# Attention inside a four-layer graph network: who copies two of eight rows, where TensorE's products with V stand, and how ScalarE's row sums are spread

## The chip, the cores and the metric

The kernel runs on one core of one Trainium2 chip. The metric is device time in microseconds (us), the median of several executions of the whole program. TensorE is the matmul engine (PE in the profile, its weight loads PEld), VectorE is DVE, ScalarE is ACT, GpSimd is POOL, and SyncE (SP) issues every DMA of this kernel.

## What is computed

`x` is 16 x 1024 x 256 and `adj` 16 x 1024 x 1024, both float32. Four layers follow each other, each of the form x = layernorm(x + layer(x, adj)). The change is in layer 0, an attention with 8 heads of 32 features whose scores get an edge bias and a mask from `adj`:

```python
edge_bias = jnp.einsum('bij,h->bhij', edge, W_e[:, 0])          # edge = adj
scores = jnp.einsum('bhid,bhjd->bhij', q, k) / math.sqrt(HD) + edge_bias
scores = jnp.where(adj_mask[:, None], scores, -jnp.inf)          # adj_mask = adj
attn = jax.nn.softmax(scores, axis=-1)
out = jnp.einsum('bhij,bhjd->bhid', attn, v)
```

Layer 1 needs the row and column sums of `adj` (its degrees), and layers 1 to 3 multiply by `adj` itself; these are plain matmul stages that the change leaves as they are.

## The kernel before, in words

The 16 batches run one after the other. A batch begins with the attention and goes on with the matmul stages of the four layers. The engines meet through counting semaphores, and each engine's order is written out by hand: what stands behind a waiting instruction on the same engine waits with it.

The attention of a batch is 64 units: 8 blocks of 128 query rows (`t`) times 8 heads (`h`), unit n = 8t + h. A unit is a 128 x 1024 float32 matrix of scores. It passes these steps:

- GpSimd makes, once for each block t, a matrix `adj_sided` of 2 x 1024 columns, whose first half is `adj` with the missing edges lowered by 1e30 and whose second half is `adj` with them raised (`no_edge`, `below`, `above`, L475, L480, L485). A head with positive edge weight uses one half, a head with negative weight the other: `shift[h]` is a register with 0 or 1024. GpSimd then copies the right half into one of five row slots, `row[:, n % ROW_SLOTS, :]` (L497), when the transposes of the unit that had the slot are done. There are two `adj_sided` buffers.
- TensorE computes the scores, two matmuls of 512 columns (L1019), into one of two pairs of PSUM banks, when VectorE has finished with unit n - 2.
- VectorE adds scores and row into the row slot and keeps the extreme of each row (L774, one custom instruction of 1024 columns and a short read of the accumulator).
- ScalarE takes the exponential in place and sums it (L599).
- TensorE transposes the 128 x 1024 probabilities in eight 128 x 128 pieces (L1038), four to a PSUM bank. ScalarE moves the first bank of four to `pT` (L609), VectorE the second (L784).
- For four units together (a group, `G` = 4, one for each 32 partitions of the output), TensorE multiplies with V in two steps of 16 matmuls (L1055, `AV_STEPS`), then spreads the reciprocal row sums with four small matmuls (L1063). ScalarE and VectorE finish the group (L627, L790, L800).

The orders are loops over turns. In turn n TensorE does the scores of unit n, the transposes of unit n - 2 (`LAG`), and, in two of four turns, a step of the product with V. VectorE does L774 of unit n and then its copy of unit n - 2; ScalarE does the exponential of unit n - 1, then its copy of unit n - 2. The product with V of group g begins in turn 4g + 6, so it reads a `pT` whose last part is written for the transposes of turn 4g + 5. ScalarE also sums each block of `adj` over its columns for the degrees (L620), two halves of 512 columns one after the other in each eighth turn.

SP does little in the attention: for the blocks 4 to 7 it copies pieces of q into the stacked layout `qs` that the scores read (twelve DMAs of 64 KB, twice in a batch), and when the seventh block's rows are copied it loads x of this batch into `x0`, which shares its memory with one of the two `adj_sided` buffers.

## Time and profile before

| | |
|---|---|
| time, median of 3 runs | 5165.23 us (5161.57 to 5166.37) |
| the profiled execution | 5177.28 us, its span 5175.5 us |
| PE busy | 4887.0 us (94%) |
| PEld (weight loads) busy | 3969.6 us (77%) |
| DVE busy | 3264.6 us (63%) |
| ACT busy | 2766.9 us (53%) |
| POOL busy | 2639.4 us (51%) |
| mean granted TensorE clock | 0.974 of full speed |

A batch takes some 320 us, of which the attention's 64 units are less than half. The shares of VectorE, ScalarE and GpSimd over the whole span are means over the attention, where they work nearly all the time, and the matmul stages, where they have little to do. Matmuls are pipelined and the profile models their ends, so a TensorE that is busy is not a TensorE at its peak. In a timeline the starts of two instructions on one engine are what can be subtracted safely; durations of neighbours overlap a little.

### The profile page before, as it was taken

Reading aid. Unit: us, or ns where it says so; the run is one execution under the profiler, and the core shown is the slowest. Engines: PE = TensorE matmul, PEld = TensorE weight load, DVE = VectorE, ACT = ScalarE, POOL = GpSimd, SP = SyncE. Lnnn points to the kernel's source line nnn. Section 1 sums busy time; section 2 is a strip of 40 time slices with the busy share of each in tenths; the row PEclk is TensorE's granted clock in tenths of the full one; section 3 lists DMA queues with packets and bytes.
Section 4 is the critical chain, followed back from the end, with each engine's and each line's share of the span. In section 5 each row is a group of like instructions: output and inputs, shape, how many; then the busy total and the mean of one; then the engine's idle time right before and its main releaser. Section 6 shows DMA issues by size and latency. Waiting matters only on the chain.

```text
span 5175.5 us, 115859 instructions
## 1 busy us (share of the span) xinstructions
PE 4887.0 (94%) x43520; PEld 3969.6 (77%) x43520; DVE 3264.6 (63%) x6560; ACT 2766.9 (53%) x5634; POOL 2639.4 (51%) x2394
## 2 busy tenths in 40 slices
PE   7999999999999999999999999999999999999998
PEld 5777777877778777787777777777787777877777
DVE  5748467484764847658376583765838557385673
ACT  5728356283662826638265382753827547284471
POOL 6438174371843718447183471835618256292651
PEclk9999999999999999999999999999999999999999
DMA  4020030200302002021120201203011030110300
GB/s 115 20 78 22 9 91 18 78 22 15 85 18 78 22 22 78 18 78 30 30 62 18 82 27 39 54 18 84 24 43 50 18 84 24 51 48 10 84 16 9
DMA packets 165509, 229.47 MB, mean 44 GB/s; under 512 B 22576, under 2 KB 123696, under 8 KB 164912
## 3 DMA queue, kind: packets, MB, share of 16 engines
q1 hardware_dynamic: 164912, 221.61, 15.6%
q8 instruction: 363, 5.95, 0.5%
q14 instruction: 234, 1.92, 0.1%
HBM read 104.08 MB, written 16.78 MB: 23 GB/s over the span
## 4 chain that ended last, share of the span: by engine, by line
PE 75%; issue 11%; ACT 6%; DVE 4%; POOL 2%; DVEq 0%; ACTq 0%; POOLq 0%
PE psum L1038 12%; PE psum L1055 8%; PE psum L959 8%; PE psum L958 8%; PE psum L957 8%; PE psum L1019 6%; PE psum L1104 4%; PE psum L1193 4%; PE psum L977 4%; ACT row L599 2%; PE psum L985 2%; PE psum L965 2%; PE psum L1133 2%; PE psum L1119 2%; ACT xn L634 1%
## 5 line engine op out<-in xcount | busy, mean ns | idle before, releaser
L774 DVE CUSTOM_DVE_ANT_0 row<-psum,row,we_neg 128x1024 f32<-128x1024 f32 x1024 | 1303.4, 1275 | 275.1 <-issue 240.0
L599 ACT ACTIVATE row<-row,neg_max 128x1024 f32<-128x1024 f32 x1024 | 1175.3, 1148 | 263.6 <-DVE neg_max L774 245.3
L1038 PEld LDWEIGHTS psum<-ident,row 128*128 128x128 f32 x8192 | 955.3, 143 | 278.6 <-ACT row L599 144.5
L497 POOL COPY row<-adj_sided 128x1024 f32 x1024 | 1042.3, 1042 | 227.2 <-PE psum L1038 203.4
L1038 PE MATMUL psum<-ident,row 128*128 128x128 f32 x8192 | 1115.6, 280 | 39.9 <-ACT row L599 12.8
L441 POOL TENSOR_SCALAR var_e<-mv 128x4 f32<-128x4 f32 x128 | 24.9, 195 | 1653.9 <-DVE mv L812 1653.9
L1019 PE MATMUL psum<-ks,qs 96*128 96x512 f32 x2048 | 749.6, 449 | 60.6 <-DVE neg_max L774 38.6
L784 DVE COPY pT<-psum 128x512 f32<-128x512 f32 x1024 | 702.7, 686 | 36.7 <-PE psum L1038 36.2
L609 ACT ACTIVATE pT<-psum 128x512 f32<-128x512 f32 x1024 | 594.3, 580 | 74.7 <-PE psum L1038 72.3
L1055 PE MATMUL psum<-pT,v_sb 128*32 128x128 f32 x16384 | 553.4, 275 | 59.8 <-issue 58.6
L957 PE MATMUL psum<-z_lo,adjT_hi 128*128 128x256 f32 x2048 | 600.0, 293 | 0.0
L959 PE MATMUL psum<-z_hi,adjT_lo 128*128 128x256 f32 x2048 | 579.7, 283 | 0.0
L958 PE MATMUL psum<-z_hi,adjT_hi 128*128 128x256 f32 x2048 | 579.3, 283 | 0.0
L1055 PEld LDWEIGHTS psum<-pT,v_sb 128*32 128x32 f32 x16384 | 423.5, 109 | 156.1 <-issue 146.3
L475 POOL TENSOR_SCALAR adj_sided<-adj_n 128x1024 f32<-128x1024 f32 x128 | 466.7, 3646 | 15.4 <-issue 4.4
L1019 PEld LDWEIGHTS psum<-ks,qs 96*128 96x128 f32 x2048 | 316.1, 193 | 164.5 <-issue 96.7
L957 PEld LDWEIGHTS psum<-z_lo,adjT_hi 128*128 128x128 f32 x2048 | 392.7, 192 | 5.6 <-issue 3.8
L958 PEld LDWEIGHTS psum<-z_hi,adjT_hi 128*128 128x128 f32 x2048 | 392.5, 192 | 5.5 <-issue 3.8
L959 PEld LDWEIGHTS psum<-z_hi,adjT_lo 128*128 128x128 f32 x2048 | 392.3, 192 | 0.0
L545 POOL TENSOR_TENSOR cur<-cur,b_bc 128x256 f32<-128x256 f32 x128 | 89.8, 738 | 555.5 <-PE psum L1170 555.5
L485 POOL TENSOR_TENSOR adj_sided<-adj_n,adj_sided 128x1024 f32<-128x1024 f32 x128 | 304.7, 2381 | 1.3
L480 POOL TENSOR_TENSOR adj_sided<-adj_n,adj_sided 128x1024 f32<-128x1024 f32 x128 | 304.5, 2379 | 1.3
(124 smaller groups left out, 7405.5 us busy)
## 6 DMA issues: line engine op xcount, KB each, us to landing
adj_n<-in_adj_dram SPq DMA_DIRECT2D x64, 1024.0 KB, 7.3
x<-in_x_dram SPq DMA_DIRECT2D x32, 1024.0 KB, 5.5
ks<-k_hi SPq DMA_DIRECT2D x256, 128.0 KB, 2.5
qs<-q_hi SPq DMA_DIRECT2D x512, 64.0 KB, 2.0
ks<-k_lo SPq DMA_DIRECT2D x128, 128.0 KB, 2.5
qs<-q_lo SPq DMA_DIRECT2D x256, 64.0 KB, 2.0
out_dram<-y_out SPq DMA_DIRECT2D x32, 512.0 KB, 3.7
w_raw<-in_L_gnn_W_dram SPq DMA_DIRECT2D x1, 512.0 KB, 9.4
```

The costliest lines, as they stand in the source:

```text
L475: nc.gpsimd.tensor_scalar(adj_sided[t % 2][:, N:2 * N], adj_n[v][:, t, :], 0.0, -MASKED, ALU.is_equal, ALU.mult).then_inc(sided.sem, 1)
L497: nc.gpsimd.tensor_copy(row[:, n % ROW_SLOTS, :], adj_sided[t % 2][:, bass.ds(shift[h], N)])\
L599: nc.scalar.activation(row[:, u % ROW_SLOTS, :], row[:, u % ROW_SLOTS, :], ACT.Exp, scale=-1.0, bias=neg_max[:, u:u + 1], accum_out=row_su ...
L609: nc.scalar.activation(pT[:, u % PT_SLOTS, k % 2 * TPH:(k % 2 + 1) * TPH, :], pT_bank(k).rearrange("p (j i) -> p j i", j=TPH), ACT.Copy)\
L774: nc.vector.tensor_tensor_reduce(row[:, n % ROW_SLOTS, :], score_pair(n), row[:, n % ROW_SLOTS, :], we_neg[:, n % H:n % H + 1], 3e38, ALU. ...
L784: nc.vector.tensor_copy(pT[:, u % PT_SLOTS, k % 2 * TPH:(k % 2 + 1) * TPH, :], pT_bank(k).rearrange("p (j i) -> p j i", j=TPH))\
L957: nc.tensor.matmul(dst, lhs_hi, rhs_lo, start=start, stop=False)
L958: nc.tensor.matmul(dst, lhs_hi, rhs_hi, start=False, stop=False)
L959: return nc.tensor.matmul(dst, lhs_lo, rhs_hi, start=False, stop=stop)
L1019: last = nc.tensor.matmul(score_bank(n, half), qs[v][0:TERMS * HD, pair % 2, h, t % 2 * P:(t % 2 + 1) * P], ks[0:TERMS * HD, half, h, :], ...
L1038: last = nc.tensor.transpose(pT_bank(k)[:, i * P:(i + 1) * P], row[:, u % ROW_SLOTS, j * P:(j + 1) * P], ident)
L1055: nc.tensor.matmul(out_ps[HD * r:HD * (r + 1), :], v_sb[:, j, h * HD:(h + 1) * HD], pT[:, u % PT_SLOTS, j, :], start=j == 0, stop=j == NT - 1)
```

## The change

- **Rows by DMA.** The rows of heads 2 and 6 are no longer copied by GpSimd: SP issues one DMA of 128 x 1024 float32 (512 KB, SBUF to SBUF) for each, with the same register offset, when the block's `adj_sided` is complete and the slot is free. Each of the two heads has a semaphore of its own. The number of row slots goes from 5 to 7; the second `adj_sided` gets 8 KB of its own, for which the area reserved for dynamic DMA scratch is set to 1024 bytes (the last line of the diff).
- **SP's order.** The twelve q copies of blocks 4 to 7 are cut in two halves and stand behind the row DMAs of blocks 2 and 4.
- **TensorE's turn.** It becomes scores, product with V, transposes (before: scores, transposes, product with V), and the product with V of group g begins in turn 4g + 7 instead of 4g + 6. The finish of a group on ScalarE and VectorE moves one turn back with it.
- **Row sums of `adj`.** ScalarE does one half of 512 columns in each fourth turn instead of two in each eighth.

```diff
@@ -46,12 +46,15 @@
     GROUPS = UNITS // G
-    ROW_SLOTS = 5
+    ROW_SLOTS = 7
+    DMA_HEADS = (2, 6)
+    POOL_HEADS = H - len(DMA_HEADS)
     PT_SLOTS = 6
     AV_STEPS = ((0, 4), (4, 8))
     EARLY_ADJ = 3
     LAG = 2
-    OUT_LAG = LAG + G + len(AV_STEPS)
+    AV_LAG = LAG + G + 1
+    OUT_LAG = AV_LAG + len(AV_STEPS)
     TURNS = UNITS + LAG + EARLY_ADJ
@@ -149,7 +155,7 @@
-        adj_sided = [at(f"adj_sided{i}", o, [P, 2 * N], F32) for i, o in enumerate((x0_at, m + 44 * KB))]
+        adj_sided = [at(f"adj_sided{i}", o, [P, 2 * N], F32) for i, o in enumerate((x0_at, sided_at))]
         v_sb = at("v_sb", m + 52 * KB, [P, NT, D], F32)
@@ -202,6 +208,10 @@
+        def pool_rows(n):
+            return n // H * POOL_HEADS + sum(h not in DMA_HEADS for h in range(n % H))
         def moves(who, k):
@@ -239,7 +250,8 @@
         v_dve = tally("v_dve", 2)
-        bias_done = tally("bias_done", UNITS)
+        bias_done = tally("bias_done", NT * POOL_HEADS)
+        row_in = [tally(f"row_in{i}", 16 * NT) for i in range(2)]
         sided = tally("sided", 3 * NT)
@@ -364,12 +376,26 @@
             def batch(b, v, has_next):
-                for pair in range(2, NP):
-                    sp.wait_ge(scores.sem, scores.at(b, 2 * H * (pair - 1)))
-                    stack_q(b, v, pair)
-                sp.wait_ge(bias_done.sem, bias_done.at(b, H * (NT - 1)))
+                for t in range(NT):
+                    sp.wait_ge(sided.sem, sided.at(b, 3 * t + 3))
+                    sp.sem_inc(sp_passed)
+                    for i, h in enumerate(DMA_HEADS):
+                        n = H * t + h
+                        if n >= ROW_SLOTS:
+                            sp.wait_ge(pT_ps.sem, pT_ps.at(b, 2 * (n - ROW_SLOTS) + 2))
+                        sp.sem_inc(sp_passed)
+                        sp.dma_start(row[:, n % ROW_SLOTS, :], adj_sided[t % 2][:, bass.ds(shift[i], N)])\
+                            .then_inc(row_in[i].sem, 16)
+                        if t in (2, 4):
+                            pair = t // 2 + 1
+                            sp.wait_ge(scores.sem, scores.at(b, 2 * H * (pair - 1)))
+                            stack_q(b, v, pair, (2 * i, 2 * i + 1))
+                sp.wait_ge(bias_done.sem, bias_done.at(b, POOL_HEADS * (NT - 1)))
+                sp.sem_inc(sp_passed)
+                sp.wait_ge(row_in[1].sem, row_in[1].at(b, 16 * (NT - 1)))
+                sp.sem_inc(sp_passed)
                 load_x(b)
@@ -470,7 +499,8 @@
-                    pool.wait_ge(bias_done.sem, bias_done.at(b, H * (t - 1)))
+                    pool.wait_ge(bias_done.sem, bias_done.at(b, POOL_HEADS * (t - 1)))
+                    pool.wait_ge(row_in[1].sem, row_in[1].at(b, 16 * (t - 1)))
                 pool.sem_inc(pool_passed)
@@ -490,12 +520,13 @@
                         pool.wait_ge(sided.sem, sided.at(b, 3 * t + 3))
-                    if n >= ROW_SLOTS:
-                        pool.wait_ge(pT_ps.sem, pT_ps.at(b, 2 * (n - ROW_SLOTS) + 2))
-                    pool.sem_inc(pool_passed)
-                    nc.gpsimd.tensor_copy(row[:, n % ROW_SLOTS, :], adj_sided[t % 2][:, bass.ds(shift[h], N)])\
-                        .then_inc(bias_done.sem, 1)
+                    if h not in DMA_HEADS:
+                        if n >= ROW_SLOTS:
+                            pool.wait_ge(pT_ps.sem, pT_ps.at(b, 2 * (n - ROW_SLOTS) + 2))
+                        pool.sem_inc(pool_passed)
+                        nc.gpsimd.tensor_copy(row[:, n % ROW_SLOTS, :], adj_sided[t % 2][:, bass.ds(shift[h], N)])\
+                            .then_inc(bias_done.sem, 1)
                     if h % 2 == 1 and h < H - 1 and t + 1 < NT:
@@ -609,16 +640,15 @@
                                     .then_inc(pT_act.sem, 1)
-                    if n % H == H - 2 and n < UNITS:
-                        t = n // H
-                        if t % 2 == 0:
+                    if n % TPH == 2 and n < UNITS:
+                        t, half = n // H, n % H // TPH
+                        if t % 2 == 0 and half == 0:
                             act.wait_ge(adj_in[t // 2].sem, adj_in[t // 2].at(b, 16))
-                        for half in range(NH):
-                            if t >= 1 or half == 1:
-                                act.wait_ge(din_done.sem, din_done.at(b, NH * t + half))
-                            nc.scalar.activation(dropped, adj_n[v][:, t, half * HALF:(half + 1) * HALF], ACT.Copy,
-                                                 accum_out=d_part[:, 0, t, half:half + 1]).then_inc(din_done.sem, 1)
+                        if t >= 1 or half == 1:
+                            act.wait_ge(din_done.sem, din_done.at(b, NH * t + half))
+                        nc.scalar.activation(dropped, adj_n[v][:, t, half * HALF:(half + 1) * HALF], ACT.Copy,
+                                             accum_out=d_part[:, 0, t, half:half + 1]).then_inc(din_done.sem, 1)
                     if 0 <= n - UNITS - LAG < EARLY_ADJ:
@@ -768,7 +798,11 @@
-                        dve.wait_ge(bias_done.sem, bias_done.at(b, n + 1))
+                        if n % H in DMA_HEADS:
+                            i = DMA_HEADS.index(n % H)
+                            dve.wait_ge(row_in[i].sem, row_in[i].at(b, 16 * (n // H + 1)))
+                        else:
+                            dve.wait_ge(bias_done.sem, bias_done.at(b, pool_rows(n + 1)))
                         dve.wait_ge(scores.sem, scores.at(b, n + 1))
@@ -1024,23 +1058,7 @@
                         pe.wait_ge(v_dve.sem, v_dve.at(b, 2))
-                    if LAG <= n < UNITS + LAG:
-                        u = n - LAG
-                        pe.wait_ge(probs.sem, probs.at(b, u + 1))
-                        for k in (2 * u, 2 * u + 1):
-                            if k >= 3 and moved_by("A", k - 3):
-                                pe.wait_ge(pT_act.sem, pT_act.at(b, moves("A", k - 2)))
-                            if k >= 3 and moved_by("D", k - 3):
-                                pe.wait_ge(pT_dve.sem, pT_dve.at(b, moves("D", k - 2)))
-                            for i in range(TPH):
-                                j = k % 2 * TPH + i
-                                last = nc.tensor.transpose(pT_bank(k)[:, i * P:(i + 1) * P],
-                                                           row[:, u % ROW_SLOTS, j * P:(j + 1) * P], ident)
-                            last.then_inc(pT_ps.sem, 1)
-                    if 0 <= n - UNITS - LAG < EARLY_ADJ:
-                        transpose_adj(n - UNITS - LAG)
-                    g, step = (n - LAG - G) // G, (n - LAG) % G
+                    g, step = (n - AV_LAG) // G, (n - AV_LAG) % G
                     if 0 <= g < GROUPS and step < len(AV_STEPS):
@@ -1064,7 +1082,22 @@
                         last.then_inc(av.sem, 1)
+                    if LAG <= n < UNITS + LAG:
+                        u = n - LAG
+                        pe.wait_ge(probs.sem, probs.at(b, u + 1))
+                        for k in (2 * u, 2 * u + 1):
+                            if k >= 3 and moved_by("A", k - 3):
+                                pe.wait_ge(pT_act.sem, pT_act.at(b, moves("A", k - 2)))
+                            if k >= 3 and moved_by("D", k - 3):
+                                pe.wait_ge(pT_dve.sem, pT_dve.at(b, moves("D", k - 2)))
+                            for i in range(TPH):
+                                j = k % 2 * TPH + i
+                                last = nc.tensor.transpose(pT_bank(k)[:, i * P:(i + 1) * P],
+                                                           row[:, u % ROW_SLOTS, j * P:(j + 1) * P], ident)
+                            last.then_inc(pT_ps.sem, 1)
+                    if 0 <= n - UNITS - LAG < EARLY_ADJ:
+                        transpose_adj(n - UNITS - LAG)
@@ -1228,7 +1261,7 @@
-    nc = _bacc.Bacc("TRN2", target_bir_lowering=False, num_devices=1)
+    nc = _bacc.Bacc("TRN2", target_bir_lowering=False, num_devices=1, dynamic_dma_scratch_size=1024)
     arrays, args = {}, []
```

What stands on TensorE before, in the steady part of an attention (x16 is sixteen matmuls as the code has them; `REGISTER_ALU` sets the value of a wait). The rows are two turns with a step of the product with V (L1055) and two without:

```order
L1019 MATMUL psum<-ks,qs_103 128x512 x2
L1038 MATMUL psum<-ident,row 128x128 x8
L1055 MATMUL psum<-pT,v_sb 32x128 x16
L1060 REGISTER_ALU
L1063 MATMUL psum<-ident,row_inv 32x128 x4
L1014 REGISTER_ALU
L1019 MATMUL psum<-ks,qs_103 128x512 x2
L1038 MATMUL psum<-ident,row 128x128 x8
L1014 REGISTER_ALU
L1019 MATMUL psum<-ks,qs_103 128x512 x2
L1038 MATMUL psum<-ident,row 128x128 x8
L1014 REGISTER_ALU
L1019 MATMUL psum<-ks,qs_103 128x512 x2
L1038 MATMUL psum<-ident,row 128x128 x8
L1055 MATMUL psum<-pT,v_sb 32x128 x16
```

And what stands there in the changed kernel, whose lines are L1053 for the scores, L1073 for the product with V, L1081 for the reciprocals and L1096 for the transposes:

```order
L1053 MATMUL psum<-ks,qs_103 128x512 x2
L1073 MATMUL psum<-pT,v_sb 32x128 x16
L1096 MATMUL psum<-ident,row 128x128 x8
L1048 REGISTER_ALU
L1053 MATMUL psum<-ks,qs_103 128x512 x2
L1073 MATMUL psum<-pT,v_sb 32x128 x16
L1078 REGISTER_ALU
L1081 MATMUL psum<-ident,row_inv 32x128 x4
L1096 MATMUL psum<-ident,row 128x128 x8
L1048 REGISTER_ALU
L1053 MATMUL psum<-ks,qs_103 128x512 x2
L1096 MATMUL psum<-ident,row 128x128 x8
```

In a turn with a product the sixteen matmuls now stand between the scores and the transposes of that turn.

GpSimd in the first block of an attention before; `adj_sided_113` and `adj_sided_114` are the two buffers, and the block's eight copies stand among the three steps that make the next block's `adj_sided`:

```order
L497 COPY row<-adj_sided_113 128x1024
L497 ISA
L497 COPY row<-adj_sided_113 128x1024
L475 TENSOR_SCALAR adj_sided_114<-adj_n_105 128x1024
L497 ISA
L497 COPY row<-adj_sided_113 128x1024
L497 ISA
L497 COPY row<-adj_sided_113 128x1024
L479 REGISTER_ALU
L480 TENSOR_TENSOR adj_sided_114<-adj_n_105,adj_sided_114 128x1024
```

The same place in the changed kernel:

```order
L528 COPY row<-adj_sided_113 128x1024
L528 ISA
L528 COPY row<-adj_sided_113 128x1024
L505 TENSOR_SCALAR adj_sided_114<-adj_n_105 128x1024
L528 ISA
L528 COPY row<-adj_sided_113 128x1024
L509 REGISTER_ALU
L510 TENSOR_TENSOR adj_sided_114<-adj_n_105,adj_sided_114 128x1024
L528 ISA
```

The third copy (head 2) is gone from between the first step and the second; head 6's is gone likewise further down.

SP in the changed kernel, from the second block's rows to the first half of the q copies for blocks 4 and 5. Before, none of the rows of L387 was there and the q copies stood behind one wait of their own:

```order
L387 DMA row<-adj_sided_114 128x1024
L385 REGISTER_ALU
L387 REGISTER_ALU
L387 DMA row<-adj_sided_114 128x1024
L380 REGISTER_ALU
L385 REGISTER_ALU
L387 DMA row<-adj_sided_113 128x1024
L392 ISA
L370 DMA qs_103<-q_hi_95 32x2x256 x2
L370 DMA qs_103<-q_lo_97 32x2x256
L370 DMA qs_103<-q_hi_95 32x2x256 x2
L370 DMA qs_103<-q_lo_97 32x2x256
L385 REGISTER_ALU
L387 DMA row<-adj_sided_113 128x1024
```

Each `row` DMA has a wait for its slot ahead of it, and the second one of block 2 (row L387 behind L385) is queued behind six q copies.

## Rows read from the trace of the kernel before

**Rows 1.** Windows: length, busy us of PE, PEld, DVE, ACT, POOL; clock, DMA, GB/s

```profile
407.10:415.80 8.70, 8.35 (x115) 6.68 (x114) 7.66 (x14) 8.10 (x16) 8.64 (x6) 1.00 0.42 93
415.80:424.50 8.70, 8.35 (x115) 6.68 (x113) 7.66 (x14) 7.33 (x16) 7.77 (x7) 1.00 0.01 2
```

**Rows 2.** Timeline of TensorE, one group: start, us, idle before

```profile
423.65 0.73 PE L1019 MATMUL psum<-ks,qs 96*128 96x512 f32 x2
424.22 1.04 PE L1038 MATMUL psum<-ident,row 128*128 128x128 f32 x8
425.19 1.08 PE L1055 MATMUL psum<-pT,v_sb 128*32 128x128 f32 x32
426.08 0.40 PE L1063 MATMUL psum<-ident,row_inv 128*32 128x128 f32 x8
426.42 0.73 PE L1019 MATMUL psum<-ks,qs 96*128 96x512 f32 x2
426.98 1.04 PE L1038 MATMUL psum<-ident,row 128*128 128x128 f32 x8
427.78 0.71 PE L1019 MATMUL psum<-ks,qs 96*128 96x512 f32 x2
428.33 1.04 PE L1038 MATMUL psum<-ident,row 128*128 128x128 f32 x8
429.12 0.71 PE L1019 MATMUL psum<-ks,qs 96*128 96x512 f32 x2
429.95 1.14 PE L1038 MATMUL psum<-ident,row 128*128 128x128 f32 x8
431.32 1.08 PE L1055 MATMUL psum<-pT,v_sb 128*32 128x128 f32 x32 [0.23 <-issue]
432.33 0.50 PE L1019 MATMUL psum<-ks,qs 96*128 96x512 f32 x1
```

**Rows 3.** Timeline of VectorE in the same group

```profile
427.32 1.28 DVE L774 CUSTOM_DVE_ANT_0 row<-psum,row,we_neg 128x1024 f32<-128x1024 f32 x1 [0.87 <-issue]
...
428.53 0.69 DVE L784 COPY pT<-psum 128x512 f32<-128x512 f32 x1
429.13 0.28 DVE L800 TENSOR_TENSOR oT<-psum,r_bc 128x128 f32<-128x128 f32 x1
429.33 1.28 DVE L774 CUSTOM_DVE_ANT_0 row<-psum,row,we_neg 128x1024 f32<-128x1024 f32 x1
...
430.53 0.69 DVE L784 COPY pT<-psum 128x512 f32<-128x512 f32 x1
...
431.22 1.26 DVE L774 CUSTOM_DVE_ANT_0 row<-psum,row,we_neg 128x1024 f32<-128x1024 f32 x1
```

**Rows 4.** Timeline of ScalarE in the same group: the exponential

```profile
428.65 1.15 ACT L599 ACTIVATE row<-row,neg_max 128x1024 f32<-128x1024 f32 x1 [0.20 <-DVE neg_max L774]
```

**Rows 5.** Waits over the span: us in total, times, longest

```profile
PE psum L1055 <- issue: 58.6, 240, 0.5
```

**Rows 6.** Timeline of TensorE, last group of a batch

```profile
516.62 0.64 PE L1055 MATMUL psum<-pT,v_sb 128*32 128x128 f32 x16 [0.40 <-issue]
```

**Rows 7.** The page's costliest groups, GpSimd: busy, mean ns, idle before

```profile
L497 POOL COPY row<-adj_sided 128x1024 f32 x1024 | 1042.3, 1042 | 227.2 <-PE psum L1038 203.4
L475 POOL TENSOR_SCALAR adj_sided<-adj_n 128x1024 f32<-128x1024 f32 x128 | 466.7, 3646 | 15.4 <-issue 4.4
L485 POOL TENSOR_TENSOR adj_sided<-adj_n,adj_sided 128x1024 f32<-128x1024 f32 x128 | 304.7, 2381 | 1.3
```

**Rows 8.** DMA issues: size of each, median us from issue to landing

```profile
adj_n<-in_adj_dram SPq DMA_DIRECT2D x64, 1024.0 KB, 7.3
ks<-k_hi SPq DMA_DIRECT2D x256, 128.0 KB, 2.5
out_dram<-y_out SPq DMA_DIRECT2D x32, 512.0 KB, 3.7
w<-in_L_gnn_W_dram SPq DMA_DIRECT2D x1, 512.0 KB, 10.2
```

More of the change, by code:

```diff
@@ L127, in gnn_stack_kernel @@
         x0 = sb("x0", [P, NT, D])
+        sided_at = place[0]
+        place[0] += 8 * KB
         region = [place[0] + 32 * KB * i for i in range(3)]
@@ L223, in gnn_stack_kernel @@
         dve_passed = sem("dve_passed")
+        sp_passed = sem("sp_passed")
         w1_hi_done = sem("w1_hi_done")
@@ L351, in stack_k, with stack_q @@
                             .then_inc(k_stacked.sem, 16)
-            def stack_q(b, v, pair):
+            def stack_q(b, v, pair, quarters=range(G)):
                 cols = slice(2 * P * pair, 2 * P * (pair + 1))
-                for r in range(G):
+                for r in quarters:
                     for part, src in enumerate((q_hi[v], q_hi[v], q_lo[v])):
@@ L410, in _ @@
                 stack_q(0, 0, pair)
+            sp.wait_ge(we_steps, 9)
+            shift = [nc.sync.value_load(side[0:1, h:h + 1], min_val=0, max_val=N) for h in DMA_HEADS]
             with sp.Fori(0, B - 2, 2) as b:
@@ L462, in _ @@
             pool.wait_ge(we_steps, 9)
-            shift = [nc.gpsimd.value_load(side[0:1, h:h + 1], min_val=0, max_val=N) for h in range(H)]
+            shift = [nc.gpsimd.value_load(side[0:1, h:h + 1], min_val=0, max_val=N) if h not in DMA_HEADS else None
+                     for h in range(H)]
             def no_edge(b, v, t):
```

## The prediction

> **What bounds the kernel now.** The page says that TensorE is nearly always busy, so I asked first where it still loses time that this change can reach. The change touches only the attention. There I read the windows, one of the length of a group of four units each: the clock is granted in full, PE is busy 8.35 of 8.70 us, DVE 7.66, ACT 8.10 and 7.33 in turn (mean 7.72), POOL 8.64 and 7.77 (mean 8.20) [rows 1]. No engine is full, and three are close. When nobody is full, a loop of waits sets the period, so next came the timelines of one group.
>
> TensorE's scores start at 423.65 and, one group later, at 432.33: a period of 8.68 us [rows 2]. The starts give each step's length. Scores to transposes is 0.57, 0.56 and 0.55 us in three turns and 0.83 in the fourth (429.12 to 429.95). Transposes to scores is 0.80 and 0.79. Transposes to the product with V is 0.97 in one turn (424.22 to 425.19) and 1.37 in the other (429.95 to 431.32). The first half of the product takes 1.01 to the next scores, the second 0.89, the reciprocals 0.34 [rows 2]. So TensorE waits in two places of a group: 0.27 us ahead of the transposes of the fourth turn, 0.40 ahead of the first half of the product.
>
> VectorE shows who is late. It waits 0.87 us for scores, starts L774 at 427.32, copies at 428.53, finishes the group before at 429.13, starts L774 again at 429.33 and copies from 430.53 on, 0.69 us long, to 431.22 [rows 3]. The product starts at 431.32 [rows 2]: it reads what this copy writes. The loop is closed: product 1.01, scores 0.57, transposes 0.97, second half 0.89, reciprocals 0.34, scores to L774 0.90 (426.42 to 427.32), VectorE 3.90 to the end of that copy, and 0.10 to the product: 8.68, the period. It is in all batches: 240 waits of the product, 16 batches by 15 groups [rows 5]. GpSimd, ScalarE and the DMAs are not in this loop. A DMA share of 0.42 beside 0.01 leaves PE and DVE at the same figures [rows 1].
>
> **The change part by part.**
>
> *TensorE's turn.* The product now comes one turn later, so the copy that it reads is two turns old, and the loop is cut. It stands between scores and transposes, which gives the exponential that the transposes wait for another 1.2 us in these turns. What is left is TensorE's own work. It has as many instructions as before. The order of neighbours changes: the product follows scores, not transposes. After transposes, the product costs 0.97 - 0.79 = 0.18 us more than scores would [rows 2]; after scores no row shows it. I bound it from both sides: 0, and 0.40, if nothing of it overlaps the scores (the product then starts after their modelled end, 0.73 from their start, and after the 0.23 us of idle that stands ahead of L1055 where it had to wait [rows 2]; 0.96 less the 0.56 of transposes). I take 0.18, since it is the same step from full-width matmuls to 32-column ones. The turns are then:
> - product, first half: 0.56 + 0.18 + 1.01 + 0.79 = 2.54 us
> - second half and reciprocals: 0.56 + 0.18 + 0.89 + 0.34 + 0.79 = 2.76
> - two plain turns of 0.56 + 0.79 = 1.35: 2.70
>
> The sum is 8.00 us.
>
> The Trainium skill, page "TensorEngine Tiling (Array Packing)", section Key Properties, says that a change of the tiling mode drains TensorE. The rows agree with an exposed 0.18 us at such a change. By this rule the number of drains, four in a group, stays as it is, and the sum too; where the drain of a 512-column matmul is longer than that of a transpose, the first rival has the price.
>
> *Does the rest keep up with 8.00?* I set the turns against VectorE, time 0 at the scores of the first-half turn: scores start at 0, 2.54, 5.30 and 6.65, transposes at 1.75, 4.51, 5.86 and 7.21. VectorE needs 1.81 us for L774 and a copy (427.32 to 428.53 and 0.60 more), 0.29 more once in a group [rows 3]. A copy must wait for the transposes' end, at most 1.14 us after their start [rows 2]. That puts L774 at 2.12, 3.93, 6.21 and 8.02 and leaves VectorE about 0.4 us idle ahead of the third. The transposes of a unit can start 2.63 us after its L774 (427.32 to 428.65 to 429.95) [rows 2 to 4]: at 8.84, 10.65, 12.75 and 14.56, where TensorE comes to them at 9.75, 12.51, 13.86 and 15.21. The smallest slack is 0.65 us. ScalarE has 7.72 us of work in a period [rows 1], under 8.00.
>
> *Rows by DMA.* GpSimd has 8.20 us in a period by the windows [rows 1]; by mean durations, eight copies of 1.042, one step of 3.646 and two of 2.381, half of 16.74, it is 8.37 [rows 7]. Left as it is it would become the bound, at 8.20 to 8.37. Two of eight copies less take 1.04 from a period: 7.16 to 7.33, hidden behind TensorE. So this part is worth nothing against 8.68 and some 0.3 us against what would be next. The DMAs cost if they are late. A row of head 2 or 6 needs its slot, free when the transposes of unit n - 7 end (5.86 + 1.10 = 6.96), and is read at 16.02: 9.06 us. The nearest rows: 128 KB within SBUF 2.5 us, 512 KB to memory 3.7, 1 MB in a burst 7.3 [rows 8]. I take 4. SP has nothing else then but six q copies between two rows. Only a 512 KB load in the start's pile of loads, 10.2, is longer [rows 8].
>
> The Trainium skill, page "DMA: Bandwidth & Descriptors", section Anatomy of one DMA, fits a DMA with 2.0 us plus bytes over 436e3; its estimate for 512 KB would be 3.2 us, which would not change the sum either.
>
> *Row sums spread.* The same work; in the loop before ScalarE has no part, and both kinds of window have PE and DVE at the same figures though ACT differs by 0.77 [rows 1]. I cost it at 0; its cover is the slack of 0.65. *Seven slots* and SP's order: 0, for the same reasons.
>
> *Sum.* 8.68 - 8.00 = 0.68 us, 15 times a batch [rows 5], is 10.2. The last group of a batch, after its last unit, waits 0.40 for the same copy [rows 6]: gone too. 10.6 us by 16 batches is 170 us. From the profiled 5177.3 us that leaves 5007; the median of before lies 12 us below its profiled execution, so I forecast 4996 us.
>
> **The rivals.**
>
> *A dearer step from scores to the product.* With 0.40 for 0.18 in two turns the period is 8.44; 0.24 by 15 and 0.40 are 4.0 us, by 16 64: 5101 us. For it: no row has this order. Against it: the step back costs little too, 1.01 from the first half to scores beside 0.89 from the second half to the equally narrow reciprocals [rows 2], so the change of width seems to cost 0.1 to 0.2 whatever stands before it. Chance 10 in 100.
>
> *The wait of the transposes stays.* If VectorE and ScalarE, both within 0.4 us of the period, fall back so far that transposes go on waiting 0.27 us, the period is 8.27 (GpSimd unrelieved would give about the same); 0.41 by 15 and 0.40, by 16, are 105: 5060 us. The slack of 0.65 speaks against it, the thin margins for it. Chance 14 in 100.
>
> *The DMAs land late (slower).* If a row takes L us, L774 waits for it, and the slot of the DMA two groups on is freed 5.8 us after (2.10 to the next L774, 2.63 to its transposes, 1.10 for them). Two periods are L + 5.8. At 10.2 that is 8.00, still nothing; from 11.5 on it is slower than before. At 13 us the period is 9.4: 0.74 by 15 by 16, less 6, are 171 us: 5336 us. Rows of the same size land in 3.7; what speaks for it is only that 512 KB within SBUF, at an address from a register, stands in no row. Chance 6 in 100.
>
> *Nothing changes.* If the wait of 0.40 moved to another wait of the same length, for instance of VectorE for scores that now come behind product and transposes, the time would be 5165. The table above has VectorE wait there, but only 0.4 of the 0.87 us and more that it waits now. Chance 5 in 100.
>
> **How the numbers follow.** The forecast, 8.0 us within 0.1, has 60 in 100, and its own range is 4965 to 5035. The first two rivals have 24 in 100 together, and lie between that and 5101. Slower has 8, the DMAs' 6 and 2 for what I don't see. No change has 5. The other 3 are below 4965: a step that costs nothing gives 7.64 by TensorE (8.00 less twice 0.18), where VectorE's 7.66 and ScalarE's 7.72 bind: 0.96 by 15 and 0.40, by 16, are 237, 4928 us. The range, 4950 to 5085, holds the forecast, the second rival, about half of the first and the near part of the faster cases, some 81 in 100; it leaves out the first rival's far end, no change and slower. A measurement of this kernel can tell about 0.2% from no change, 10 us. Faster by more than that 0.87, within it 0.05, slower 0.08.
>
> **What would show it.** In the changed kernel's timeline a group should be 8.0 us from scores to scores, with PE starts at the distances above; the waits of the product (58.6 us, 240 times) should be gone, and PE idle little. The windows should show POOL near 7.2. `row` DMAs should land in about 4 us, and no L774 should wait for one. The forecast is wrong if scores to product is well over 0.74 us, if transposes still wait for exponentials, or if L774 has DMAs as its releaser.

## The result, and the profile after

The changed kernel takes 4995.19 us (median of 4 runs, 4994.82 to 4997.91). Beside it the kernel before took 5165.8 us (5161.57 to 5173.74, 4 runs). The ratio is 0.9669, with a 95% interval of 0.9652 to 0.9686: 3.3% faster, 171 us. The forecast was 4996 us.

The windows of the changed kernel, of the length that a group has now (length, then busy us of PE, PEld, DVE, ACT and POOL, clock, DMA share, GB/s):

```profile
402.00:409.90 7.90, 7.90 (x114) 6.51 (x113) 7.58 (x15) 7.49 (x17) 7.37 (x6) 1.00 0.42 121
409.90:417.80 7.90, 7.90 (x114) 6.51 (x113) 7.58 (x15) 7.49 (x17) 7.69 (x4) 1.00 0.18 68
```

Where [rows 1] had PE at 8.35 of 8.70, it is now at 7.90 of 7.90: no idle is left on it. VectorE and ScalarE stay 0.3 to 0.4 us under, GpSimd (7.37 and 7.69) 0.2 to 0.5. The timeline of TensorE over a group (start, us, what):

```profile
412.22 0.71 PE L1053 MATMUL psum<-ks,qs 96*128 96x512 f32 x2
412.87 1.08 PE L1073 MATMUL psum<-pT,v_sb 128*32 128x128 f32 x32
413.88 1.09 PE L1096 MATMUL psum<-ident,row 128*128 128x128 f32 x8
414.72 0.71 PE L1053 MATMUL psum<-ks,qs 96*128 96x512 f32 x2
415.37 1.08 PE L1073 MATMUL psum<-pT,v_sb 128*32 128x128 f32 x32
416.26 0.40 PE L1081 MATMUL psum<-ident,row_inv 128*32 128x128 f32 x8
416.60 1.09 PE L1096 MATMUL psum<-ident,row 128*128 128x128 f32 x8
417.44 0.71 PE L1053 MATMUL psum<-ks,qs 96*128 96x512 f32 x2
417.99 1.04 PE L1096 MATMUL psum<-ident,row 128*128 128x128 f32 x8
418.78 0.71 PE L1053 MATMUL psum<-ks,qs 96*128 96x512 f32 x2
419.33 1.04 PE L1096 MATMUL psum<-ident,row 128*128 128x128 f32 x8
```

The next scores start at 420.12, 7.90 us after the first. No row has an idle time in brackets; the two waits of [rows 2] are gone. Scores to product is 0.65 us, where the prediction had 0.74; transposes behind a product take 0.84 to the next scores (413.88 to 414.72, 416.60 to 417.44), where it had 0.79. Two times minus 0.09 and two times plus 0.05 make 0.08 of the 0.1 us between 8.00 and 7.90; the plain turns, 1.34 for 1.35, make the rest.

The page's DMA issues give the row DMAs (KB, median us to landing):

```profile
row<-adj_sided SPq DMA_DIRECT2D x256, 512.0 KB, 3.2
```

**Where the 183 us between the two profiled executions are** (spans 5175.5 and 4992.9). They are read from the timelines: an attention goes from the start of a batch's first L774 (L808 after) to the end of its last one, the first projection behind it is L1074 (L1107 after), and the later stages are taken by their starts:

| stretch | before | after | difference |
|---|---|---|---|
| attention, mean of batches 1 to 15 | 136.38 us | 125.03 | -11.35 by 15 = -170.2 |
| attention, batch 0 | 136.08 | 132.43 | -3.7 |
| end of attention to the first projection, all batches | 117.1 | 113.2 | -4.0 |
| matmul stages of layers 1 to 3, all batches | 2448 | 2441 | -7.3 |
| scores ready to the first L774, and the stage ahead of it | 142.0 | 146.5 | +4.5 |
| before the first L774 of all | 57.1 | 55.1 | -2.0 |

Batch 0 gains least. Its third L808 waits for a row DMA (VectorE's timeline of the changed kernel, then SP's):

```profile
65.57 1.28 DVE L808 CUSTOM_DVE_ANT_0 row<-psum,row,we_neg 128x1024 f32<-128x1024 f32 x1 [7.94 <-DMA row<-adj_sided]
```

```profile
59.34 0.60 SPq L370 DMA_DIRECT2D qs<-q_lo  x1
62.25 26.63 SPq L387 DMA_DIRECT2D row<-adj_sided  x5
```

The DMA is issued at 62.25, behind the last of 24 q copies (59.34), and lands at 65.5: the engine that was to bring the row was busy issuing something else. In eight further batches the same row is 1.0 to 1.1 us late, in a ninth 0.9. In all, L808 waits for a row in ten places, each in the first block of a batch.

At the end of each batch's attention TensorE still waits, but for another (its timeline, changed kernel):

```profile
498.34 1.08 PE L1073 MATMUL psum<-pT,v_sb 128*32 128x128 f32 x32 [0.41 <-DVE oT L834]
```

In [rows 6] the last product waited 0.40 us for a copy. Now it waits 0.41 for L834, VectorE's finish of the group before, which must leave the bank.

At the six jumps of the program's loop over batches (ahead of batches 2, 4 and so on to 12) the first L808 waits for nothing that the profile shows, and longer than before:

```profile
679.93 1.28 DVE L808 CUSTOM_DVE_ANT_0 row<-psum,row,we_neg 128x1024 f32<-128x1024 f32 x1 [3.86 <-issue]
```

In the kernel before, the first L774 of this batch starts at 695.81 after 2.56 us of such a wait. The six waits are 2.6 to 2.8 us there and 3.8 to 4.0 in the changed kernel.

### The profile page after: what moved, and what is told of

The parts are those of the page before. It is cut to its first block, busy times and chain, and to the rows that moved or that the text cites. A ratio compares the mean times of both kernels' runs of the same rounds, so it can differ in the third digit from the quotient of the medians.

```text
span 4992.9 us, 116935 instructions
## 1 busy us (share of the span) xinstructions
PE 4771.5 (96%) x43520; PEld 3923.6 (79%) x43520; DVE 3244.1 (65%) x6560; ACT 2720.9 (54%) x5634; POOL 2386.7 (48%) x2138
## 4 chain that ended last, share of the span: by engine, by line
PE 88%; DVE 4%; ACT 3%; issue 2%; POOL 2%; SPq 1%; DMA 0%; DVEq 0%; POOLq 0%; ACTq 0%
PE psum L1096 20%; PE psum L1073 10%; PE psum L1053 9%; PE psum L993 8%; PE psum L992 8%; PE psum L991 8%; PE psum L1226 4%; PE psum L1011 4%; PE psum L1137 4%; PE psum L1166 2%; PE psum L1152 2%; PE psum L999 2%; ACT xn L664 1%; ACT adjT_hi L622 1%; POOL rstd L475 1%
## 5 line engine op out<-in xcount | busy, mean ns | idle before, releaser
L808 DVE CUSTOM_DVE_ANT_0 row<-psum,row,we_neg 128x1024 f32<-128x1024 f32 x1024 | 1306.4, 1277 | 62.4 <-issue 23.4
L1096 PE MATMUL psum<-ident,row 128*128 128x128 f32 x8192 | 1112.5, 280 | 8.6 <-ACT row L630 5.7
L1096 PEld LDWEIGHTS psum<-ident,row 128*128 128x128 f32 x8192 | 939.2, 143 | 189.6 <-issue 113.8
L528 POOL COPY row<-adj_sided 128x1024 f32 x768 | 786.3, 1045 | 241.6 <-PE psum L1096 220.8
L1053 PE MATMUL psum<-ks,qs 96*128 96x512 f32 x2048 | 737.9, 443 | 69.9 <-DVE neg_max L808 47.4
L1073 PEld LDWEIGHTS psum<-pT,v_sb 128*32 128x32 f32 x16384 | 416.7, 109 | 187.0 <-issue 187.0
L1073 PE MATMUL psum<-pT,v_sb 128*32 128x128 f32 x16384 | 553.6, 276 | 8.8 <-DVE oT L834 8.8
L1053 PEld LDWEIGHTS psum<-ks,qs 96*128 96x128 f32 x2048 | 317.4, 194 | 82.0 <-DVE neg_max L808 54.9
```

The source lines that it names most:

```text
L528: nc.gpsimd.tensor_copy(row[:, n % ROW_SLOTS, :], adj_sided[t % 2][:, bass.ds(shift[h], N)])\
L808: nc.vector.tensor_tensor_reduce(row[:, n % ROW_SLOTS, :], score_pair(n), row[:, n % ROW_SLOTS, :], we_neg[:, n % H:n % H + 1], 3e38, ALU. ...
L1053: last = nc.tensor.matmul(score_bank(n, half), qs[v][0:TERMS * HD, pair % 2, h, t % 2 * P:(t % 2 + 1) * P], ks[0:TERMS * HD, half, h, :], ...
L1073: nc.tensor.matmul(out_ps[HD * r:HD * (r + 1), :], v_sb[:, j, h * HD:(h + 1) * HD], pT[:, u % PT_SLOTS, j, :], start=j == 0, stop=j == NT - 1)
L1096: last = nc.tensor.transpose(pT_bank(k)[:, i * P:(i + 1) * P], row[:, u % ROW_SLOTS, j * P:(j + 1) * P], ident)
```

## The experiments

All are edits of the kernel before or of the changed kernel, timed beside the kernel before on the same chip.

**e1: TensorE's order alone.** The kernel before with the moved block and the lag, nothing else (a name in brackets stands for a whole block of code):

```diff
-    OUT_LAG = LAG + G + len(AV_STEPS)
+    AV_LAG = LAG + G + 1
+    OUT_LAG = AV_LAG + len(AV_STEPS)
-                    (transposes)
-                    g, step = (n - LAG - G) // G, (n - LAG) % G
-                    (product)
+                    g, step = (n - AV_LAG) // G, (n - AV_LAG) % G
+                    (product)
+                    (transposes)
```

> The kernel before with TensorE's new turn alone (product with V between scores and transposes, one turn later); all rows still copied by GpSimd into five slots, row sums in pairs. If the loop through VectorE's copy was the limit and GpSimd stands next, the group goes from 8.68 to 8.2-8.37 us and the time to 5070 us (5055 to 5085), with GpSimd without idle time in the attention. Rival: the order alone gives everything, the group is 7.9 us as in the changed kernel and the time is 4985 us; then the DMAs for the rows did nothing.

Measured: 5037.37 us, ratio 0.9739 (0.9723 to 0.9755), 135 us faster. So the order alone brings four fifths of the gain. The group's length, from TensorE's timeline of this run:

```profile
437.10 0.72 PE L1020 MATMUL psum<-ks,qs 96*128 96x512 f32 x2
...
445.53 0.71 PE L1020 MATMUL psum<-ks,qs 96*128 96x512 f32 x2
...
453.54 0.71 PE L1020 MATMUL psum<-ks,qs 96*128 96x512 f32 x2
```

Two groups take 16.44 us, 8.22 each, and VectorE waits for GpSimd (its timeline):

```profile
435.18 1.28 DVE L775 CUSTOM_DVE_ANT_0 row<-psum,row,we_neg 128x1024 f32<-128x1024 f32 x1 [0.23 <-POOL row L498]
...
439.51 1.28 DVE L775 CUSTOM_DVE_ANT_0 row<-psum,row,we_neg 128x1024 f32<-128x1024 f32 x1 [0.63 <-POOL row L498]
```

GpSimd is next in line, as forecast, and at the 8.20 us that its windows gave rather than the 8.37 of its mean durations. But 5037 lies 18 us under my range, and the attention is 128.1 us, only 3 longer than in the changed kernel, not 0.3 by 15. By the starts of L775 in batch 1 the first six groups take 7.3 to 8.2 us, the next eight 8.5 and 7.9 in turn, and the last 7.5: GpSimd has a lead at the start and no `adj_sided` to make in the last block, so it sets the length in part of a batch only.

**e2: the lag alone.**

```diff
-                    g, step = (n - LAG - G) // G, (n - LAG) % G
+                    g, step = (n - AV_LAG) // G, (n - AV_LAG) % G
```

> The kernel before with the product with V one turn later, but still behind the transposes. It reads copies that are a turn old, so if that wait was all, the group falls to about 8.1 us and the time to 5030 us. My theory of the order says no: pT has six slots, the copies of the unit six later wait for the group's last product, and that product now stands behind the transposes that they copy, so both copying engines wait in order; the group is 8.7 to 8.8 us and the time 5165 to 5195 us.

Measured: 5204.9 us, ratio 1.0067 (1.005 to 1.0083), slower, 10 us above my range. TensorE's scores are 8.90 us apart, and the copy waits for the reciprocals (L1064), the end of a group's products (PE, then DVE):

```profile
438.10 0.73 PE L1020 MATMUL psum<-ks,qs 96*128 96x512 f32 x2
...
447.00 0.50 PE L1020 MATMUL psum<-ks,qs 96*128 96x512 f32 x1
```

```profile
441.08 0.69 DVE L785 COPY pT<-psum 128x512 f32<-128x512 f32 x1 [0.79 <-PE psum L1064]
```

**e11: the place alone**, in the changed kernel, the product between scores and transposes but in its old turn:

```diff
-    AV_LAG = LAG + G + 1
+    AV_LAG = LAG + G
```

> The changed kernel with the product with V between scores and transposes, but not one turn later (group g from turn 4g + 6). It then reads copies of transposes that TensorE issued just ahead of the scores, so TensorE stands and waits for VectorE's L774 and copy, at least 0.9 us and by the same kind of table as in the prediction 1.6 to 1.7 us in each group: 9.3 to 9.6 us a group, 5330 to 5400 us. Rival: the place between scores and transposes is what counts and the lag is of little weight, under 5100 us.

Measured: 5388.57 us, ratio 1.0424 (1.0407 to 1.044). The wait stands where it was said to (TensorE's timeline):

```profile
444.54 1.08 PE L1073 MATMUL psum<-pT,v_sb 128*32 128x128 f32 x32 [1.50 <-DVE pT L818]
```

Each half of the edit alone loses, 33 us (e2) or over 200 (e11, with the rest of the change in place); together they gain. The lag frees the product from a fresh copy; the place keeps the six slots of `pT` from running out.

**e3: the DMAs alone**, the changed kernel with TensorE's old block and lag and the paired row sums.

```diff
-    AV_LAG = LAG + G + 1
+    AV_LAG = LAG + G
-    (product), (transposes)
+    (transposes), (product)
-                    if n % TPH == 2 and n < UNITS:
+                    if n % H == H - 2 and n < UNITS:      (both halves, as before)
```

> The changed kernel with TensorE's old turn and lag and the row sums in pairs: rows of heads 2 and 6 by DMA, seven slots, SP's new order. Theory: GpSimd is not in the loop, the group stays 8.68 us, the time is that of before plus what the DMAs cost at the first batch (8 us) and at the loop's jumps (up to 7 us): 5165 to 5182 us. Rival: GpSimd was part of the limit, and the group gets shorter by 0.1 us or more, 5140 us or less.

Measured: 5177.33 us, ratio 1.0008 (0.9997 to 1.0019): no difference. TensorE's 240 waits are there as in [rows 5] (waits: us in total, times, longest; in this kernel L1090 is the product with V and L1073 the transposes):

```profile
PE psum L1090 <- issue: 59.8, 240, 0.5
POOL row L528 <- PE psum L1073: 382.3, 242, 10.7
```

GpSimd waits 382 us for slots beside 203 in [rows 7]: its work got less and it only waits more.

**e4: the changed kernel without the spread row sums.** ScalarE does them again as two halves in each eighth turn.

```diff
-                    if n % TPH == 2 and n < UNITS:
+                    if n % H == H - 2 and n < UNITS:
+                        for half in range(NH):
```

> The changed kernel with the row sums of adj in pairs again, two halves in each eighth turn. Theory: the slack of 0.65 us covers it or nearly so, the group is 7.90 to 7.95 us and the time 4995 to 5010 us. Rival: a 1.4 us block on ScalarE delays exponentials until TensorE waits, the group of these turns is 8.1 us or more, 5020 us or more.

Measured: 5013.1 us (5010.32 to 5015.53), ratio 0.9694 (0.9678 to 0.9711), some 18 us more than the changed kernel in medians, 13 by the ratios to the kernel before (0.9694 less 0.9669). That is 3 us above my range. The group keeps its length nearly: by the starts of L809 it is 7.90 and 7.96 us in turn in batch 1, and the attention is 125.5 us in the mean beside 125.0, so my theory holds there. What I had left out is the last block: its paired sums stand at unit 62, and delay the last exponentials (TensorE's timeline):

```profile
497.30 1.14 PE L1097 MATMUL psum<-ident,row 128*128 128x128 f32 x8 [0.43 <-ACT row L630]
...
499.65 1.08 PE L1074 MATMUL psum<-pT,v_sb 128*32 128x128 f32 x32 [0.78 <-DVE oT L835]
```

From the last L809 to the first projection it is 7.73 us in a batch, 7.07 in the changed kernel: 0.66 by 16 is 10 us; the attentions' 0.4 by 16 are 7. Together they are 17; the two profiled executions, which are 15 apart, have 2.6 less in the rest of the batches.

**e8, e9: how late may a row DMA be?** Each waits for the transposes of 2, or 4, units later:

```diff
-                            sp.wait_ge(pT_ps.sem, pT_ps.at(b, 2 * (n - ROW_SLOTS) + 2))
+                            sp.wait_ge(pT_ps.sem, pT_ps.at(b, 2 * (n - ROW_SLOTS + LATE) + 2))
```

> The changed kernel with each row DMA held until the transposes of two units later (n - 5 instead of n - 7), with seven slots still. By my table 9.06 us lie between the slot's release and the row's use, now 5.1 us, and a DMA lands in 3.2 us. Theory: hidden as before, the group stays 7.90 us, 4995 to 5000 us. Rival: less slack than I worked out, L774 waits for row DMAs in each group and the time is 5020 us or more.

> The changed kernel with each row DMA held until the transposes of unit n - 3. The row is then released about 1.1 us before it is read and lands in 3.2 us. By my loop (row lands, 2.1 us to the next unit's L774, 2.63 to its transposes, 1.1 for them, 3.2 for the DMA) a group takes 9.0 us: 1.1 by 240 is 260 us more, 5250 us (5220 to 5290), and L774 waits for row DMAs in each group. Rival: VectorE's other work hides most of it and the time stays under 5100 us.

Measured: 4996.23 us with 2 (ratio 0.9657, 0.9641 to 0.9674), 5327.78 us with 4 (1.0303, 1.0281 to 1.0326). So 5.1 us of the 9 are enough and about 1 is not (these times are estimates from the prediction's table). The size with 4 was off by 78 us, and 38 above its range. VectorE's and SP's timelines show why:

```profile
444.05 1.28 DVE L809 CUSTOM_DVE_ANT_0 row<-psum,row,we_neg 128x1024 f32<-128x1024 f32 x1 [1.69 <-DMA row<-adj_sided]
...
453.70 1.28 DVE L809 CUSTOM_DVE_ANT_0 row<-psum,row,we_neg 128x1024 f32<-128x1024 f32 x1 [2.08 <-DMA row<-adj_sided]
```

```profile
440.56 0.55 SPq L388 DMA_DIRECT2D row<-adj_sided  x1
...
449.83 0.55 SPq L388 DMA_DIRECT2D row<-adj_sided  x1
```

This group is 9.65 us; the 333 us over the changed kernel make 9.3 by 240 groups. The loop is the one I wrote down, but here the DMAs take 3.5 and 3.9 us from issue to use, not 3.2, and L809 waits for row DMAs 234 times, 421 us in all.

**e10: five slots** instead of seven (`ROW_SLOTS = 5`).

> The changed kernel with five row slots instead of seven. Rows by DMA and by GpSimd are released two units later; the DMA has 5.1 us for its 3.2, and GpSimd, at 7.2 us of work in 7.9, had five slots before. Theory: no change, 4995 to 5000 us. Rival: GpSimd's longer steps for the next block need the two slots more now that the turns are shorter, VectorE waits for GpSimd's rows, 5010 us or more.

Measured: 4996.33 us, ratio 0.9663 (0.9648 to 0.9678). The two slots more, and the memory for them, are worth nothing here.

**e5: the q copies behind the first rows.** In the changed kernel the q copies of blocks 2 and 3 are issued in the batch's own beginning:

```diff
+                    if t == 0:
+                        stack_q(b, v, 1)          (behind block 0's row DMAs)
-                    stack_q(b + 1, 1 - v, 1)
-            for pair in range(2):
-                stack_q(0, 0, pair)
+            stack_q(0, 0, 0)
```

> The changed kernel with the twelve q copies for blocks 2 and 3 issued behind the row DMAs of block 0 in every batch, not ahead of them. The first batch's attention was 132.4 us beside 125.0 of the others, and VectorE waited 7.9 us for the row DMA, which stood on SP behind 24 q copies. Theory: about 7 us of that come back in the first batch and nothing elsewhere, 4988 us (4984 to 4992). Rival: the wait only moves (q needed, or the DMA is slow for another reason), 4995 us.

Measured: 4987.08 us (4978.27 to 5009.23), ratio 0.9647 (0.9624 to 0.967); the interval overlaps that of the changed kernel. Inside the profile the theory is right for its batch: batch 0's attention is 125.6 us, 6.8 less. It is wrong for the rest. The other attentions are 125.2 us in the mean, 0.2 more each (the batches 1 to 3, which have 125.6 to 125.8, are above it). And the waits at the six jumps are 2.7 to 3.2 us, 5.6 less in all. Its five executions spread from 4978 us at a mean clock of 0.980 to 5009 at 0.970, so that the median says little about some microseconds.

**e6, e7: the first row DMAs held back**, without and with the edit of e5:

```diff
+                    if t == 0:
+                        sp.wait_ge(logits.sem, logits.at(b, 1))
```

> The changed kernel with the first row DMAs of a batch held until VectorE has done its first L774. Where the loop jumps back (before batches 2, 4, ...) VectorE waits for something that the profile does not name, 2.6 us before and 3.9 us after the change, while instruction packets are read by the same DMA engines, whose share is 97% there now and 51% before. Theory: the row DMAs delay the instruction reads; held back, the wait falls back to about 2.6 us, 7 jumps by 1.2 us are 8 us, but the row of unit 2 is then 1 to 2 us late in each of 16 batches, 16 to 30 us: 5000 to 5020 us in all, with the wait at the jump shorter. Rival: the longer wait has nothing to do with these DMAs and stays at 3.9 us.

> Both edits of the two runs before. Theory: their effects add, the first batch loses its 7.9 us wait, the rest is as with the held rows alone, so 6 to 8 us under that run. Rival: with the rows held the q copies stand behind a later DMA and the first batch gains nothing.

Measured: 4999.84 us (ratio 0.9664, 0.9649 to 0.9678) and 4996.45 us (0.9658, 0.9643 to 0.9672). e6 is at the lower end of its range; e7 is 3.4 us under it in medians, not 6 to 8, though the first batch's attention gets 6.2 us shorter and the profiled executions differ by 7.3. The unnamed waits ahead of L808 (waits: total, times, longest) in the changed kernel and then in e6:

```profile
DVE row L808 <- issue: 23.4, 7, 4.0
...
DVE row L808 <- DMA row<-adj_sided: 17.5, 10, 7.9
```

```profile
DVE row L810 <- issue: 17.5, 6, 3.1
DVE row L810 <- DMA row<-adj_sided: 41.3, 16, 8.0
```

With held rows the waits at the jumps are 2.6 to 3.1 us, near the 2.6 to 2.8 of the kernel before; the hold costs what it was said to cost, 41.3 us of waits for rows where the changed kernel has 17.5 (the last line of each). By queue, in the wait at the first jump (packets, MB, share of 16 engines), of the changed kernel from 676.1 to 679.9 and then of e6 from 677.4 to 680.2:

```profile
q1 hardware_dynamic: 345, 1.06, 72.8%
q14 instruction: 2, 0.02, 1.0%
```

```profile
q1 hardware_dynamic: 64, 0.06, 6.3%
q14 instruction: 2, 0.02, 1.9%
```

In the changed kernel the row DMAs are under way during this wait, and instruction packets pass beside them. e3, which has TensorE's old order, has the long waits too (3.8 to 4.1 us, queue q1 at 69.3% in the first), and e1, which has no row DMA, the short ones (2.5 to 2.8, q1 at 3.8%). e5 has short ones without a hold: there the first row DMA is issued 0.65 us before L808 starts (676.12 and 676.77), in the changed kernel 5.1 us before (674.82 and 679.93). So the wait is longer where rows are on the queues during it, with one exception: e4's third jump waits 2.9 us with q1 at 97.9%. That it is a wait for instruction reads is not proved, since no row names the release.

**e12: heads 3 and 6 by DMA, with the edit of e5** (`DMA_HEADS = (3, 6)`).

> The changed kernel with the q copies of blocks 2 and 3 behind block 0's row DMAs, and heads 3 and 6 by DMA instead of 2 and 6. In the changed kernel nine batches wait 1.08 us for the row of unit 2, and with the q copies moved 16 of them 0.9 us; the row of unit 3 is needed a turn later. Theory: 8 to 14 us under the run with heads 2 and 6 and q copies moved, 4973 to 4981 us, unless more drops of the clock take it back. Rival: GpSimd's row of unit 2, behind its 3.65 us step, is now the late one and nothing is gained.

Measured: 4992.92 us (4988.73 to 5000.24), ratio 0.9659 (0.9644 to 0.9673): no gain, where 4973 to 4981 us were expected. No L808 waits for a row any more, and yet batch 1's attention is 125.78 us, as long as e5's 125.76. VectorE in e12, and TensorE ahead of it:

```profile
370.59 1.28 DVE L808 CUSTOM_DVE_ANT_0 row<-psum,row,we_neg 128x1024 f32<-128x1024 f32 x1 [0.31 <-PE psum L1053]
```

```profile
367.61 1.94 PE L1096 MATMUL psum<-ident,row 128*128 128x128 f32 x8 [0.57 <-ACT row L630]
369.20 1.20 PE L1053 MATMUL psum<-ks,qs 96*128 96x512 f32 x2
370.20 1.91 PE L1096 MATMUL psum<-ident,row 128*128 128x128 f32 x8
```

Transposes take 1.94 us where they take 1.04 in the steady part: from 367.6 to 372.0 us the granted clock is 0.50, the lower of TensorE's two levels (1.2 GHz); TensorE had been idle for 1.86 us ahead of the third scores (366.24). e5 has the same idle time and transposes of 1.94 us in this place, with the row 1.08 us late. So TensorE's slow units seem to hide the row's lateness, and with it its removal; no run takes them away. Of the kernels made, none is clearly faster than the changed one.

## Why the prediction was right, point by point

- **The loop.** Right. Cutting it (e1) gave 135 us with GpSimd and DMAs as they were; leaving it (e3) gave nothing with their relief. e2 and e11 show that the edit needs both its halves. The prediction named the lag's effect, and did not say that the six `pT` slots make the new place necessary (e2's 240 waits of the copies for L1064 show it).
- **The period.** 8.00 forecast, 7.90 measured. The term was the exposed step from scores to the product, taken as 0.18 us; it is 0.10 (0.65 less 0.55), partly paid back by 0.05 more behind each product. The dear end, 0.40, is excluded. The page "TensorEngine Tiling (Array Packing)" of the Trainium skill, section Key Properties, has a drain at each mode change; the rows agree with 0.1 to 0.2 us exposed at the change to the narrow matmuls, and no longer behind 512 columns than behind 128. That this step is the drain, no row shows.
- **Does the rest keep up.** Right: PE has no idle time in the steady part, and VectorE is at 7.58 of 7.90. POOL was to be near 7.2 and is at 7.37 and 7.69, still under the period.
- **GpSimd as the next bound.** Right in kind (e1: 8.22 us a group); mis-sized in effect. The DMAs are worth 24 us (5037 in e1 to 5013 in e4), not 0.3 by 240: the attentions of the batches 1 to 15 are 40 us shorter in all, and batch 0 loses 6 of them again and the jumps some 7.
- **The row DMA's time.** 4 us taken, 3.2 measured, hidden down to a slack of 5.1 (e8). The page "DMA: Bandwidth & Descriptors" of the Trainium skill, section Anatomy of one DMA, has the fit that the prediction quotes for DMAs that GpSimd issues. These are SP's, and their median meets its estimate of 3.2 us. No L774 was to wait for a row: in the steady part none does, but ten in the first blocks do, a sign of being wrong that the prediction had named.
- **Row sums, 0.** Wrong: 13 to 18 us (e4), 10 of them in the last units of each batch, which the steady group doesn't show, and the rest by 0.06 us in every second group.
- **SP's order, 0.** Wrong by 7.7 us, once, which batch 0 gains less than the others, for a wait of 7.9: the prediction looked at the steady state and not at batch 0, where 24 q copies stand ahead of the first row.
- **The last group, 0.40.** The wait changed its cause and kept its size (0.41). What the stretch gained, 0.25 us in a batch, is less.
- **The sum.** It said 170 us from one profiled execution to the other, and these differ by 183. The period that I had too long gives 0.1 by 240, 24 us more. Against it stand batch 0 (7.7), the stretch ahead of the first L774 (4.5), the end of each attention (0.25 gained for 0.40, 2.4) and the attentions of the batches 1 to 15, which gain 11.35 us each and not 0.78 by 15 (5.3): 4 us are left. The matmul stages (7.3) and the start (2.0) make the 13. Between the medians these 13 are missing, since the profiled execution of the kernel before lies 12 us above its median. That the terms left out met the period's 24 us, and the forecast the median to 1 us, is chance.

The clock's part: the mean granted clock is 0.974 before and 0.978 after (span and clock, the two kernels):

```profile
core 0: 5175.5 us, clock 0.974
```

```profile
core 0: 4992.9 us, clock 0.978
```

(1 - 0.974) by 5175.5 is 135 us, (1 - 0.978) by 4992.9 is 110. Up to 25 us of difference thus lie in where the stretches at the lower level fall. The stages behind the attention, whose code is the same, got 7.3 us shorter, and the clock goes with it: from the first projection to the first matmul of layer 1 (L1104, after L1137) seven of the batches 0 to 14 take 19.0 to 20.0 us in the kernel before, at a granted clock of 0.87 to 0.99; the other eight, and all of the changed kernel, take 18.9 us at 1.00.

## What to carry to other kernels

When no engine is full, look for the loop: subtract starts on each engine until the pieces add up to the period, and change the piece that closes it. Then ask which engine or buffer closes the next loop: here GpSimd at 8.2 us, and the six `pT` slots, which made half of the edit worse than none. Price the first and the last turn of a loop on their own, and the first batch too: the three terms that were missing (last exponentials, first row DMA, last product) all stood there.

## What the hardware showed that I had not expected

- A 512 KB copy within SBUF at a register's address lands in a median of 3.2 us, less than the 3.7 of a store of that size [rows 8], but at the jump ahead of batch 2, behind two stores of 512 KB, two of them took 5.6 us in the median.
- A change from 128-column to 32-column weights cost 0.10 us behind two 512-column matmuls (0.65 for 0.55) and 0.18 behind transposes (0.97 for 0.79).
- The same program's time goes with its mean granted clock: the kernel before, timed beside the experiments, took 5161.6 to 5162.3 us at 0.979 and 5174.6 to 5180.2 us at 0.974. e5 and e12 have the same attention within 0.2 us, and their profiled executions differ by 6.7 us, the mean clock being 0.979 and 0.975.
- The unnamed wait of VectorE at the first jump was 2.56 us (before), 2.79 (e1), 2.80 (e5) and 2.85 (e6) with DMA queue q1 at 4 to 6%, and 3.86 (changed kernel) and 4.06 (e3) with it at 69 to 73%. What it waits for stays open.
